# State space layer of a two-layer block: states turned back and summed in PSUM by TensorE, gate in channel rows, convolution read from PSUM, delta product from stacked f32r parts

## The edit

- Convolution: ScalarE writes the first tap straight from PSUM into `u`, and VectorE adds the other three reading PSUM; the three positions at the border of the halves are multiplied by `carry` in PSUM by ScalarE.
- Delta product: the dt rows stand three times among 128 rows (`DT_AT`), as rounded value, rounded value and remainder, with the weights as rounded value, remainder and rounded value. One f32r matmul of 80 rows takes the place of an f32 one of 16 rows.
- States: for each state TensorE turns both token tiles, ScalarE multiplies both by C (`weigh_state(n, j)`), and TensorE turns the product back to channel rows and sums it in banks 4 and 5 with `D * u`. VectorE's `add_state` is gone.
- Gate: it stays in channel rows, normalised by ScalarE, so it isn't turned. Behind the last state the sum is gated in two halves; TensorE turns these onto x, which it has put into banks 0 and 1, and the norm reads x from PSUM.
- FFN weights: GpSimd makes the rounded part of tile 0 and its remainder ahead of the norm, ScalarE that of tile 1 behind the gate, and GpSimd splits tile 1 behind the norm. ScalarE's two rounded copies within the state loop (at n = 12 and 13) are gone.

```diff
-XD = DR + 2 * NS
 PE_CONV = 3
 PROJECTED = (0, 1, 3, 2)
-CONVOLVED = (0, 3, 1, 2)
+CONVOLVED = (0, 1, 3, 2)
...
+DT_AT = 0, 32, 64
+DT_ROWS, B_AT, C_AT, XD = 80, 96, 112, 128
 DECAY_BANKS = 3
 TURN_BANK = 6
-SUM_BANK = 4
-FFN_ORDER = (1, 0)
+Y_BANK = 4
+LAST_TURN = (6, 7), (3, 2)
...
+    dtw_parts = sb("dtw_parts", [DT_ROWS, DI], F32R)
+    dt_parts = sb("dt_parts", [DT_ROWS, S], F32R)
...
-            for t in range(F_RAW):
-                split_ffn(nc.gpsimd, t)
+            pool.wait_ge(f_in[0], 16)
+            nc.gpsimd.tensor_copy(f_w[:, 0, 0], f_raw[:, 0]).then_inc(f_whi, 1)
+            split_ffn(nc.gpsimd, 0)
...
-            norm_pool(pool, fn, FFN_ORDER)
+            norm_pool(pool, fn, range(TT))
+            split_ffn(nc.gpsimd, 1)
...
-                nc.scalar.activation(xpad[:, t, DC - 1:], bank[t][:, :], ACT.Copy).then_inc(a_xpad, 1)
+                before = bank[t][:, T - DC + 1:T]
+                nc.scalar.activation(before, before, ACT.Copy, scale=carry).then_inc(a_cut, 1)
+                act.wait_ge(a_cut, i + 1)
+                if t == PE_CONV:
+                    nc.scalar.activation(xpad[:, DC - 1:], bank[t][:, :], ACT.Copy).then_inc(a_xpad, 1)
+                else:
+                    nc.scalar.activation(u[:, t, DC - 1:], bank[t][:, 0:S - DC + 1], ACT.Identity, bias=one("cvb", t),
+                                         scale=one("cvw", t * DC)).then_inc(a_first_tap, 1)
...
+            act.wait_ge(dtw_loaded, 16)
+            nc.scalar.activation(dtw_parts[:, :], dtw[:, :], ACT.Copy).then_inc(a_dtw_hi, 1)
...
+            nc.scalar.activation(dt_parts[:, :], bank[4][0:DT_ROWS, :], ACT.Copy).then_inc(a_dt_hi, 1)
+            act.wait_ge(a_xdbl_blank, 1)
+            nc.scalar.activation(xdbl[B_AT:XD, :], bank[4][B_AT:XD, :], ACT.Copy).then_inc(a_xdbl, 1)
...
-            def weigh_state(n):
-                act.wait_ge(a_turn, (n + 1) * TT + 1)
-                need(act, a_ysum, n)
-                nc.scalar.activation(ysc[:, (n + 1) % 2, :], bank[TURN_BANK][:, :], ACT.Copy,
-                                     scale=xdT[:, 0, DR + NS + n:DR + NS + n + 1]).then_inc(a_ysc, 1)
+            def weigh_state(n, j):
+                act.wait_ge(a_turn, n * TT + j + 1)
+                need(act, a_ysum, n - 1)
+                nc.scalar.activation(ysc[:, n % 2, j, :], bank[LAST_TURN[0][j]][:, :], ACT.Copy, scale=xdT[:, j, n:n + 1]
+                                     ).then_inc(a_ysc, 1)
+            def weigh_last(half, j):
+                n, cols = NS - 1, slice(2 * half * P, (2 * half + 2) * P)
+                act.wait_ge(a_turn, n * TT + half * TT + j + 1)
+                need(act, a_ysum, n - 1)
+                nc.scalar.activation(ysc[:, n % 2, j, cols], bank[LAST_TURN[half][j]][:, cols], ACT.Copy,
+                                     scale=xdT[:, j, n:n + 1]).then_inc(a_ysc, 1)
+            def gate_normed(t):
+                act.wait_ge(a_zshift, 1)
+                nc.scalar.activation(zgate[:, t, :], xz[:, t, T:S], ACT.Identity, bias=zshift[:, t:t + 1],
+                                     scale=rstd[:, t:t + 1]).then_inc(a_zn, 1)
+            def gate_silu(half):
+                act.wait_ge(a_zn, ST)
+                two = zgate[:, 2 * half:2 * half + 2, :]
+                nc.scalar.activation(two, two, ACT.Silu).then_inc(a_zsilu, 1)
...
-            for n in range(NS):
+            for t in range(3):
+                decayed(0, t)
+            act.wait_ge(a_xdTps, 1)
+            nc.scalar.activation(xdT[:, :, :],
+                                 bank[5][:, 0:TT * XD].rearrange("p (j k) -> p j k", j=TT)[:, :, C_AT:C_AT + NS],
+                                 ACT.Copy).then_inc(a_xdT, 1)
+            for t in range(2):
+                gate_normed(t)
+            decayed(0, 3)
+            value_out(0)
+            for t in range(2, ST):
+                gate_normed(t)
+            value_out(1)
+            for n in range(1, NS):
                 for t in range(ET):
                     decayed(n, t)
...
-                    if n and t == 2:
-                        weigh_state(n - 1)
-                if n in HI_AT:
-                    ffn_hi(HI_AT.index(n))
+                    if t in (1, 2):
+                        weigh_state(n - 1, t - 1)
+                if n + 1 < 2 * NP:
+                    value_out(n + 1)
             nc.scalar.preload_act_table_set("silu_and_others")
-            act.wait_ge(a_zgate, TT)
-            nc.scalar.activation(zgate[:, :, :], zgate[:, :, :], ACT.Silu).then_inc(a_zsilu, 1)
-            weigh_state(NS - 1)
-            ffn_hi(F_SPLIT - 1)
+            for j in range(TT):
+                weigh_last(0, j)
+            gate_silu(0)
+            weigh_last(1, 0)
+            gate_silu(1)
+            for t in range(1, F_SPLIT):
+                ffn_hi(t)
...
+            for j in range(TT):
+                act.wait_ge(fn.xn, TT + j + 1)
+                nc.scalar.activation(x[:, j, :], bank[j][:, :], ACT.Copy).then_inc(a_xout, 1)
...
-            taps_done = cuts_done = 0
...
-                dve.wait_ge(a_xpad, i + 1)
-                before = xpad[:, t, T:T + DC - 1]
-                nc.vector.tensor_scalar(before, before, carry, None, ALU.mult).then_inc(a_cut, 1)
-                cuts_done += 1
-                dve.wait_ge(a_cut, cuts_done)
...
+            dve.wait_ge(a_edge, 1)
+            taps_done = 0
+            for i, t in enumerate(t for t in PROJECTED if t != PE_CONV):
+                dve.wait_ge(a_first_tap, i + 1)
                 for k in range(1, DC):
-                    c.then_inc(a_tap, 1)
-                    taps_done += 1
-                    dve.wait_ge(a_tap, taps_done)
-                    c = nc.vector.scalar_tensor_tensor(u[:, t, :], xpad[:, t, k:k + S], one("cvw", t * DC + k), u[:, t, :],
-                                                       ALU.mult, ALU.add)
+                    late = DC - 1 - k
+                    c = nc.vector.scalar_tensor_tensor(u[:, t, late:], bank[t][:, 0:S - late], one("cvw", t * DC + k),
+                                                       u[:, t, late:], ALU.mult, ALU.add)
+                    if k < DC - 1:
+                        c.then_inc(a_tap, 1)
+                        taps_done += 1
+                        dve.wait_ge(a_tap, taps_done)
                 c.then_inc(a_convd, 1)
+            dve.wait_ge(a_dtw_hi, 1)
+            rows = slice(DT_AT[1], DT_AT[1] + DR)
+            nc.vector.tensor_tensor(dtw_parts[rows, :], dtw[rows, :], dtw_parts[rows, :].bitcast(F32), ALU.subtract
+                                    ).then_inc(a_dtw_lo, 1)
             for t in range(ST):
                 gate_stats(t)
+            dve.wait_ge(a_dt_hi, 1)
+            rows = slice(DT_AT[2], DT_AT[2] + DR)
+            nc.vector.tensor_tensor(dt_parts[rows, :], bank[4][rows, :], dt_parts[rows, :].bitcast(F32), ALU.subtract
+                                    ).then_inc(a_dt_lo, 1)
...
-            def add_state(n):
-                dve.wait_ge(a_turn, (n + 2) * TT)
-                dve.wait_ge(a_y, n + 1)
-                nc.vector.scalar_tensor_tensor(y[:, :], bank[TURN_BANK + 1][:, :],
-                                               xdT[:, 1, DR + NS + n:DR + NS + n + 1], y[:, :],
-                                               ALU.mult, ALU.add).then_inc(a_y, 1)
             first_drive(0)
             first_drive(1)
-            dve.wait_ge(a_zT, TT)
             for n in range(NS):
-                need(dve, a_turn, n * TT if n >= 2 else 0)
+                need(dve, a_turn, (n - 1) * TT if n >= 2 else 0)
                 for t in range(ET):
                     scan(n, t)
                     if n == 0 and t < 2:
                         first_drive(t + 2)
-                    if n and t == 1:
-                        add_state(n - 1)
-                if n == 0:
-                    dve.wait_ge(a_xdT, 1)
-                    dve.wait_ge(a_turn, TT)
-                    nc.vector.tensor_copy(y[:, :], bank[TURN_BANK + 1][:, :]).then_inc(a_y, 1)
-            add_state(NS - 1)
-            dve.wait_ge(a_zsilu, 1)
-            dve.wait_ge(x_loaded, 16)
+            n, cols = NS - 1, slice(2 * P, 4 * P)
+            dve.wait_ge(a_turn, (n + 2) * TT)
+            nc.vector.tensor_scalar(ysc[:, n % 2, 1, cols], bank[LAST_TURN[1][1]][:, cols], xdT[:, 1, n:n + 1], None, ALU.mult
+                                    ).then_inc(a_ysc_dve, 1)
             dve.wait_ge(gains_ready, 1)
...
+            for half in range(2):
+                two = slice(2 * half, 2 * half + 2)
+                dve.wait_ge(a_ysum, NS + half)
+                dve.wait_ge(a_zsilu, half + 1)
+                nc.vector.scalar_tensor_tensor(gated[:, two, :].rearrange("p t s -> p (t s)"), bank[Y_BANK + half][:, :],
+                                               gains[:, 0:1], zgate[:, two, :].rearrange("p t s -> p (t s)"),
+                                               ALU.mult, ALU.mult).then_inc(a_gated, 1)
```

(160 more changed lines are left out.)

83 lines of the change are left out of this document (27 added, 56 removed).

## What the kernel has to compute

```python
x = x + tanh(g_xattn[0]) * L0_xattn_ref(ctx_1024, layernorm(x))   # state space layer, gate from x
x = x + tanh(g_ffn[0])   * L0_ffn_ref(layernorm(x))               # 512 -> 1408 -> 512, silu gate
x = x + tanh(g_xattn[1]) * L1_xattn_ref(layernorm(x), ctx_1024)   # 16 heads, key and value from ctx
x = x + tanh(g_ffn[1])   * L1_ffn_ref(layernorm(x))               # 8 experts, top 2

def L0_xattn_ref(hidden_states, z):           # DI = 512 channels, DS = 16 states
    x = einsum('ed,bld->bel', in_proj_w, hidden_states)
    xc = causal_conv(x, conv_w, 4 taps, per channel)
    u = silu(xc + conv_b)
    x_dbl = einsum('ke,bel->bkl', x_proj_w, u)
    dt_lo, Bm, Cm = x_dbl[:, :16], x_dbl[:, 16:32], x_dbl[:, 32:48]
    delta = softplus(einsum('er,brl->bel', dt_proj_w, dt_lo) + dt_proj_b)
    A = -exp(A_log)
    def step(state, d_t, B_t, C_t, u_t):      # over the sequence
        state = state * exp(d_t * A) + (d_t * u_t) * B_t
        return state, einsum('be n,bn->be', state, C_t)
    y = scan(step) + D * u
    return swapaxes(y * silu(z), 1, 2)
```

## Where the time went without the edit

| us of the span | what runs | PE busy | DVE busy | ACT busy | POOL busy | granted PE clock |
|---|---|---|---|---|---|---|
| 0 to 10 | loads, projection | 5.50 | 0.94 | 2.20 | 1.23 | 1.00 |
| 10 to 24 | convolution, dt, B and C | 11.10 | 12.85 | 7.46 | 0.46 | 1.00 |
| 24 to 44 | delta, first state | 19.06 | 16.41 | 13.82 | 12.96 | 0.74 |
| 44 to 95 | states | 36.80 | 51.00 | 37.91 | 46.46 | 1.00 |
| 95 to 117 | states, to the last scan | 13.18 | 21.75 | 19.34 | 20.18 | 0.99 |
| 117 to 128 | gate, norm, turn | 6.25 | 6.76 | 2.67 | 1.07 | 0.66 |
| 128 to 414 | FFN, attention, experts | 271.8 | 182.5 | 162.3 | 152.4 | 0.90 to 1.00 |

### Its profile

How to read it: one execution, slowest core, us unless ns; L and a number is a source line. 1 busy time by engine, 2 the same in 40 slices (tenths; PEclk the granted TensorE clock), 3 DMA queues, 4 the chain that set the end, 5 groups by cost and what they waited for, 6 DMA issues and landing times.

```text
span 414.2 us, 6199 instructions; the slowest of 8 cores (409.7 to 414.2 us)
## 1 busy us (share of the span) xinstructions
PE 363.7 (88%) x2234; PEld 305.8 (74%) x2234; DVE 292.2 (71%) x478; ACT 245.7 (59%) x385; POOL 234.8 (57%) x154
## 2 busy tenths in 40 slices
PE   5889677777648999989899999999999799979996
PEld 2227455555427889978789999899897689969995
DVE  1978999999975655776667667667567567943354
ACT  2457777778842555563866868778586463361510
POOL 1028899999921022425696769888773154655550
PEclk9968999999987999999999999999999969998999
DMA  7759500000012656321446232221500013436101
GB/s 183 244 175 267 197 0 0 2 0 1 10 68 101 201 205 193 113 78 51 126 156 224 74 95 72 72 76 53 204 0 1 2 28 125 152 154 242 63 2 51
DMA packets 9246, 42.07 MB, mean 102 GB/s; under 512 B 992, under 2 KB 1120, under 8 KB 7680
## 3 DMA queue, kind: packets, MB, share of 16 engines
q1 hardware_dynamic: 9216, 41.68, 31.2%
HBM read 41.12 MB, written 0.56 MB: 101 GB/s over the span
## 4 chain that ended last, share of the span: by engine, by line
PE 52%; DVE 23%; ACT 10%; issue 7%; POOL 4%; DMA 3%; SPq 0%; DVEq 0%; ACTq 0%; POOLq 0%
PE bank L364 17%; DVE state L950 11%; PE bank L1577 6%; PE bank L1460 6%; PE bank L1385 5%; PE bank L1512 5%; PE bank L1491 3%; POOL e_w L551 3%; ACT bank L642 3%; DMA f_raw<-ffn_w 2%; DVE u L918 2%; PE bank L1434 2%; DMA small<-small 2%; ACT f_w L606 1%; PE bank L1303 1%
## 5 line engine op out<-in xcount | busy, mean ns | idle before, releaser
L505 POOL TENSOR_TENSOR drive<-du,Brow 128x1024 f32<-128x1024 f32 x30 | 70.1, 2357 | 12.9 <-DVE state L950 7.4
L950 DVE TENSOR_TENSOR_SCAN state<-bank,drive 128x512 f32<-128x512 f32 x64 | 73.2, 1200 | 0.5 <-PE bank L1315 0.5
L392 POOL TENSOR_TENSOR c_w<-c_raw,c_w 128x1024 fp32r<-128x1024 f32 (+1 forms) x24 | 50.9, 2122 | 36.6 <-ACT c_w L712 36.6
L551 POOL TENSOR_TENSOR e_w<-e_raw,e_w 128x2048 fp32r<-128x2048 f32 (+1 forms) x9 | 40.9, 4540 | 28.5 <-ACT e_w L803 18.6
L1577 PE MATMUL bank<-e_xT,e_w 128*128 128x256 f32 x384 | 51.3, 296 | 2.9 <-POOL e_w L551 2.9
L1577 PEld LDWEIGHTS bank<-e_xT,e_w 128*128 128x128 f32 x384 | 50.3, 205 | 4.4 <-POOL e_w L551 3.9
L642 ACT ACTIVATE bank<-delta,aneg 128x512 f32<-128x512 f32 x64 | 43.8, 688 | 7.0 <-DVE state L950 6.8
L1362 PE MATMUL bank<-ident,state 128*128 128x128 f32 x128 | 18.3, 288 | 23.8 <-DVE state L950 23.8
L1362 PEld LDWEIGHTS bank<-ident,state 128*128 128x128 f32 x128 | 14.5, 146 | 30.8 <-DVE state L950 30.2
L1385 PEld LDWEIGHTS bank<-f_xT,f_w 128*128 128x128 f32 x264 | 33.7, 197 | 2.7 <-DVE f_w L399 2.0
L1385 PE MATMUL bank<-f_xT,f_w 128*128 128x256 f32 x264 | 34.7, 290 | 0.8 <-DVE f_w L399 0.6
(11 more groups left out here) (182 smaller groups left out, 791.2 us busy)
## 6 DMA issues: line engine op xcount, KB each, us to landing
e_raw<-expert_w SPq DMA_DIRECT2D x8, 1536.0 KB, 8.4
f_raw<-ffn_w SPq DMA_DIRECT2D x11, 768.0 KB, 5.4
c_raw<-attn_w SPq DMA_DIRECT2D x16, 512.0 KB, 3.8
Brow<-B_rows SPq DMA_DIRECT2D x3, 1024.0 KB, 11.1
c_raw<-attn_w SPq DMA_DIRECT2D x8, 256.0 KB, 4.1
v_w_first<-value_w SPq DMA_DIRECT2D x1, 1536.0 KB, 13.1
state<-x_gate SPq DMA_DIRECT2D x1, 1024.0 KB, 9.6
Brow<-B_rows SPq DMA_DIRECT2D x2, 512.0 KB, 4.8
```

Source lines behind the costliest of these rows:

```text
L392: eng.tensor_tensor(c_w[:, p % 2, 1, at:to], c_raw[:, at:to], c_w[:, p % 2, 0, at:to].bitcast(F32), ALU.subtract).then_inc(c_wlo[w], 1)
L505: nc.gpsimd.tensor_tensor(drive[:, n % 2, two], du[:, two, :], bc(Brow[:, n, :].unsqueeze(1), [P, 2, S]), ALU.mult).then_inc(a_drive_pool, 1)
L551: nc.gpsimd.tensor_tensor(e_w[e % E_SPLIT][:, 1, first:last], e_raw[:, e % E_RAW, first:last], e_w[e % E_SPLIT][:, 0, first:last].bitcast( ...
L950: nc.vector.tensor_tensor_scan(state[:, n % 2, t], bank[at % DECAY_BANKS][:, :], drive[:, n % 2, t], 0.0, ALU.mult, ALU.add).then_inc(a_sc ...
```

## A guess before measuring

The prediction took VectorE to bound the kernel where the change acts, at about 5.1 us a state, with GpSimd just behind. Its terms: 416.3 - 5.5 (opening) - 4.8 (loop) - 3 (behind it) + 1 = 404 us, range 399 to 410.

## Timing with the edit

The kernel now needs 2.9% less time.

The changed kernel takes 403.98 us (median of four runs) against 415.69 us before, a ratio of 0.971 (95% interval 0.967 to 0.975); beside later runs on another chip it was 0.973 (0.968 to 0.978). The profiled execution took 403.5 us, its slowest core 401.5 us.

A forecast was written before the change was run, and what follows sets the result against it.

The forecast's parts named there:

- term for the loop: State loop: VectorE's add leaves, GpSimd at 4.7 and ScalarE at 4.8 us then bound; 4.8 for 5.1 us, 4.8 us over 15 states.
- term for the opening: Ahead of the first scan: delta product 3 us, untaken tap scaling on VectorE 2 us, gate's turn 0.5 us; 5.5 us saved.
- term behind the loop: Behind the last state: whole turn and sum, gating and residual replaced by half pieces, a weighing and one gating; 3 us less.
- Given back: FFN weights: second tile split behind the norm, so its buffer comes free and the fourth tile loads later; 1 us lost.
- stronger rival: Loop: ScalarE's seventh instruction falls between exps feeding the scans; 5.9 us a state, 12 us over the loop, 419 us; slower, chance 0.03.

## Looking back

### Why the prediction was right in its sum and wrong in three of its terms

The forecast was 404 us, measured were 403.98 us. The sum is right because errors cancel, which is luck: it took 5.5 us from the opening, 4.8 from the loop and 3 from the stretch behind it, less 1 given back; the traces have 4.7, 8.9 and -1.1, and 1.1 given back.

**The main cause.** VectorE's queue set the pace of the 16 states, and the change took one of its five instructions a state away. Four scans that start 1.11 us apart and the add, with nothing between them, make 5.12 us before; without the add it is 4.46 us, so the add cost 0.66 us, a little less than the 0.72 us that it is listed with, and 14 states take 62.9 in place of 71.7 us. With an add of that length put back into the changed kernel a state took 5.12 to 5.23 us and the gain was gone (420.5 against 420.53 us for the kernel before on one chip). With nothing but that add cut to 8 columns in the kernel before a state took 4.59 us and the kernel 413.5 in place of 420.5 us. That TensorE sums in another order, with 16 transposes a state in place of 8 transposes and a matmul, does not show in the loop: it idles there (39.6 of 45 us busy), as ScalarE does.

**The term for the loop was too small** by 4 us (4.8 forecast, 8.9 measured over 14 states), because of two bounds that don't bind as they were taken. The prediction let ScalarE bound at seven instructions of 0.69 us, 4.8 us a state. But 0.69 us is how long one takes, not how far apart they start: back to back they start 0.57 to 0.62 us apart in the changed kernel, and ScalarE was busy for 42.1 of 45 us at ten states, 4.2 us a state. GpSimd was taken at 2 x 2.36 us. Its drives start 2.32 us apart (six in 13.97 us), 4.64 us a state, and that is more than 4.46; but it may run ahead of the scans by part of a state, begins the loop with such a lead, and VectorE eats 0.18 us of it a state. In the profile five of the eight cores reach this bound on the way, and from then on their states are 4.64 us apart. The 14 states took 62.5 us in the cores that never reached it and up to 64.7 us in the one that did first.

**The term for the opening was about right (5.5 against 4.7 us), its parts were not.** The convolution gave its 2 us: from ScalarE's first read of the projection to the last silu it takes 8.6 in place of 10.6 us. The gate that isn't turned gave 0.9 us. The delta product was to give 3 us, net of 1.4 us for the rounded copy and its remainder. The row that priced it does not bear this out: 6.07 us and the last softplus of 0.70, less four softplus of 0.70 and the 1.4 us, are 2.6 us. And that row came from a core whose granted clock was 0.55 from 24 to 30 us; the other cores took 4.4 to 5.7 us, and with the f32 product put back into the changed kernel most cores took 3.67 us. At that clock products and softplus take 4.4 us in f32 and 2.9 us stacked, and the copy and remainder put 1.2 us in front of them: what is left up to the last softplus is 0.2 us. (Against the kernel before, products and softplus got 2.7 us shorter, with 1.4 us in front; 1.2 us of this is the clock that the old product happened to have.) Behind it, in core 0, TensorE has nothing to do at 30 to 32 us (0.00 us busy) while VectorE makes the first drives and scans. Its granted clock is 0.98 to 1.00 up to there, and 0.58 on average over the next 4 us, mostly the 1.2 GHz level and not the 2.4 GHz one. That is where the products of the skip term D times u stand: they take 3.5 us where they take 2.0 us at full clock, and behind them wait the first state's turn, its weighing on ScalarE and, in ScalarE's queue, the exps of the second state. With the f32 product put back the low clock came earlier, from 25 to 28 us (0.50, core 0), where it costs less: the first scan came 2.9 us behind the last softplus, and 2.0 us in the one core that had no low clock there. TensorE was busy from 28 us on (3.5 of 4 us), its clock 0.94 to 1.00, and the third state began 1.3 us earlier after the projection. Two cores of the changed kernel had their low clock earlier and full clock from 32 us on, and there too the third state came 1.4 us sooner after the first scan (10.13 in place of 11.5 us). So the stacked product costs 1.3 us here, up to the third state, in place of saving 3. The Trainium skill, "TensorE: Matmul & The Clock Gate", Part 1, says that the throttled clock is the default state and activity releases it; the trace of the changed kernel agrees (0.58 after the idle 2 us, 1.00 again from 36 us). The other one is not told by it alone: with the f32 product the 0.50 from 25 to 28 us came while TensorE was busy (2.00 of the 2 us before it, all 3.00 in it). What brings the low clock there stays open; shown is what it costs when it falls on the D times u products.

**The term behind the loop had the wrong sign.** It was to give 3 us, as half a turn, half a sum and one gating in channel rows are shorter than whole ones. From the last scan to the first FFN product it takes 10.6 in place of 9.5 us. Part of this, by 0.6 to 0.9 us, goes with the clock: in seven of the eight cores it was at about half around the last scan (core 0: 0.53 from 100 to 103 us), and in the one that kept 1.00 the stretch took 9.7 us, in one such core of a later run of the same kernel 10.0 us. This compares cores; no run isolates it. That the 3 us did not come even there has two reasons. The rows that priced the old stretch, 1.97 us for eight transposes and 2.47 us for the sum, came from a core with a clock of 0.61 from 117 to 121 us; the six cores with a clock of 1.00 took 1.1 and 1.9 us. And while the new pieces are shorter when summed by duration, in TensorE's one queue they stand behind each other. The turn of the last state's first half could start when two of the four last scans are done, but the sum of the state before is in front of it and waits 1.75 us for ScalarE; the turn of the second half waits for the weighing and sum of the first; and x goes into PSUM (1.72 us, f32) ahead of the sum that the gate waits for. Without these x matmuls the stretch to the statistics was 4.95 in place of 5.80 us. The sum's place ahead of the turn was read from the chain and not tried.

**Given back** was 1 us of FFN for the later split of the second tile. The FFN is 0.6 us longer and the attention 0.5 us; the split is on the chain (GpSimd at 113.6 us, then the load until 124.2 us), but no run isolates it, and half a microsecond is what cores differ by.

**The stronger rival**, that the seventh instruction of ScalarE would stretch a state to 5.9 us, did not come: a state took 4.46 to 4.64 us, and in the slowest core all 64 scans together waited 0.2 us.

### What to carry to other kernels

Where an engine has no idle time over a whole stretch, the gain of taking an instruction from it is that instruction's distance from start to start, times its count, until the next engine bounds (here 0.66 us for an add listed at 0.72); bound the other engines by such distances too (VectorE 1.11 us for a scan listed at 1.20, ScalarE 0.6 for 0.69), and ask how far a slower producer is ahead when the stretch begins. A stretch of many small steps over an in-order queue is read by who stands in front of whom, not by adding durations: splitting work in halves did not make this one shorter. Look at the granted clock of a row before pricing by it: two of the three terms here were priced at about half clock. And before a product is made shorter, look at what TensorE does next: if it then idles, the clock can take the gain back.

### What the runs showed of the hardware

An add of VectorE whose two inputs lie in SBUF runs into GpSimd where the old add, with one input in PSUM, did not. With it put back into the changed kernel, GpSimd's drives went from 2.40 to 2.6 us in the mean (2.59 in core 1, 2.60 in core 3; 2.36 in the kernel before). In the loop each add starts 0.1 to 0.3 us before the end of a drive of 2.36 us and ends 0.6 us after it, and the drive behind it takes 2.8 to 2.9 us. In four cores the adds took 0.83 us, and a state 5.23 us in place of 5.12. In core 3, one of the other four, 13 of the 15 adds took 0.72 us and the first 1.98 us, but in the last state it took 3.28 us, with GpSimd's remainder of the FFN weights beside it. The timeline of core 3 (start, length):

```profile
108.90 3.43 POOL L412 TENSOR_TENSOR f_w<-f_raw,f_w 128x1536 fp32r<-128x1536 f32 x1
109.59 3.28 DVE L1013 SCALAR_TENSOR_TENSOR dtw<-dtw,minus_half 80x512 f32<-80x512 f32 x1
112.80 1.21 DVE L998 TENSOR_TENSOR_SCAN state<-bank,drive 128x512 f32<-128x512 f32 x1
```

The add starts while GpSimd runs and ends 0.5 us after it; where it meets less of GpSimd it takes 0.72 us. The old add of 0.72 us ran wholly beside such a subtraction in the kernel before (core 1, 114.48 us) and kept its length. The last state took 7.8 us in the cores where this happened, 5.5 us in the others. The Trainium skill, "SBUF — State Buffer", "SBUF: two separate sides", calls the port pair that VectorE and GpSimd share an exclusive lock and names VectorE instructions with two SBUF inputs as ones that take it; this trace agrees.
